# Preparation of a latent-attention kernel: order of loads, operands from PSUM, and late weights

## The chip, the cores and the metric

The program runs on the 8 cores of one Trainium2 chip, without exchange between them. The metric is device microseconds of the slowest core for one launch.

## What is computed

A layer of attention with three branches (over compressed keys, over 32 selected tokens, over all tokens) is followed by two layers of local attention with a feed-forward part. Only the start of the first layer matters here:

```python
y = _layernorm(x)                                   # 1024 tokens of 128
nq = _rms(y @ w_cq, g_qnorm)                        # query latents, 96
ckv = _rms(y @ w_ckv, g_kvnorm)                     # key/value latents, 32
k_rope = _rope(y @ w_krope / N_HEAD, cos, sin)      # 64, one for all heads
k1 = concatenate([ckv @ w_dk_nope, k_rope])
kw, vw = y @ w_wink, y @ w_winv                     # keys and values of the third branch
scores = y @ w_imp; idx = top_k(scores, 32)         # selection for the second branch
sel = y[idx]; ks, vs = sel @ w_selk, sel @ w_selv
out = (g0 * a1 + g1 * a2 + g2 * a3) @ w_proj
```

Each core takes a run of tokens of one of the two sequences and computes its last 384 queries against 1024 keys.

## The kernel before

Three stages follow each other, each a block of code for five engines: `prepare`, `latent_attention` and `later_layers`. Between two blocks all engines meet, so a stage starts when the last engine has finished the stage before. PSUM is `ps`, 8 banks of 512 words.

**prepare** works on x in 16 tiles of 128 tokens, in 4 chunks of 4 (`CH`). Chunks 0 and 1 are the core's 1024 slots; they become `y`, transposed `yT`, and everything that is projected from it. Chunks 2 and 3 are the whole sequence in its own order; they become `late["yn"]`, from which the attention selects tokens.

- SP issues chunks 0 and 1 (L148), eight `small` loads (L150), `first` (wwinv, wk; L152) and `weights` (L154: twelve pieces of wq, four of cs, res, wproj4, two of wp, iota, cs2, wselk, wselv), and waits until all weights have landed. Scalar issues ident (L260) and chunks 2 and 3 (L262).
- Vector (DVE) takes statistics of chunks 0 and 1 (L162 to L167; `var` is a TENSOR_SCALAR over 4 columns), normalises them (L173), takes the statistics of chunks 2 and 3, copies the latents from PSUM to `z` and `zq` (L193, L196), sums squares (L199, L201), forms `msq` (L203, L204), rotates the keys (L210 to L213), scales `zk` and `zqn` (L215, L216), builds two block-diagonal tiles (L225) with the eight `yn` between and behind (L173), splits off `kL1` (L231), and copies the last `V` (L233).
- Scalar (ACT) computes inverse roots (L267, L269), copies `yT` (L283), `wqnT` (L287), `wkh` (L290), squares (L292, L294), `yTh` (L300), seven `V` (L277), and `kx1`, `kH1`, `nqT`, `wq` (L307 to L316).
- GpSimd (POOL) clears the two diagonal tiles (L238) and the padding rows 96 to 127 of `qp[0]` and `kp[0]` (L243), writes ones into two rows of `qp[0]` (L245), and then computes `wkl` (L250), `yTl` (L254) and `cN` (L256).
- Tensor (PE) transposes y (L326), then weights (L333, L335), computes the latents (L342, banks 2 to 5), six of the eight value products (L352, banks 0 and 7 in turn), transposes `zk` and `zqn` (L360, L365), computes the absorbed weights (L371), and the last two values.

**latent_attention** runs a list of steps written out by hand, the same for all engines; each step on Tensor fills one of three pairs of banks. At its start SP clears the semaphores of the stage before and issues the key rows (L512), GpSimd clears the padding rows of `kp[1]` and `qp[1]` (L820, L822), Tensor multiplies the residual (L571) and the window keys (`kA`, L590 to L592), and Vector rotates these (L889, L890). L877 is the low part of the queries, from `qs` to `qs`; the transfers of `qp` wait for it. Step `wvo` (L675) is the first to read late weights. L932 closes each of the eight pairs of heads.

Of the kernel before, what the change touches and what calls it, by code (L numbers as in the profile page):

```python
# [18 lines left out]
F32 = mybir.dt.float32  # L19
# [56 lines left out]
def prepare(nc, ins, K, late, ps, S):  # L76
    NT = 2 * KT
    CH = 4
    EARLY = 6
    with ExitStack() as ctx:  # L80
        def sb(name, shape, dt=F32):
# [20 lines left out]
        z = sb("z", [P, KT, LAT])  # L102
        zq = sb("zq", [P, QT, QL])
# [17 lines left out]
        small = [(wlat[:], ins["w_lat"]), (cosn[:], ins["cos_keys"]), (cols[:], ins["cols"]), (kx1[QK:, :], ins["key_rows"]),  # L121
# [5 lines left out]
            (K["res"][:], ins["x_own"].rearrange("(t p) c -> p t c", p=P)),  # L127
            (late["wproj4"][:], w_proj.rearrange("(g p) c -> p g c", p=P)),
# [28 lines left out]
        @block.vector  # L157
        def _(dve):
# [24 lines left out]
            for c in range(2, 4):  # L183
                statistics(c)
# [20 lines left out]

            x1, x2 = z[:, :, KVL:KVL + HALF], z[:, :, KVL + HALF:LAT]
# [8 lines left out]
            dve.tensor_tensor(zk[:, :, ROPE:], z[:, :, 0:KVL], rrms[:, 0:KT].unsqueeze(2).to_broadcast([P, KT, KVL]), ALU.mult).then_inc(S("zk"), 1)  # L215
            dve.tensor_tensor(zqn[:], zq[:], rrms[:, KT:].unsqueeze(2).to_broadcast([P, QT, QL]), ALU.mult).then_inc(S("zq"), 1)  # L216

            dve.wait_ge(S("weightsT"), 1)
            dve.wait_ge(S("diag_zero"), 2)
            for n, dst in enumerate((wdk_diag, late["diag"])):  # L220
                if n:
                    normalise(2)
                for r in range(4):
                    rows = slice(32 * r, 32 * r + 32)
                    dve.tensor_copy(dst[rows, :, rows], ps[rows, 6, P * n:P * (n + 1)].rearrange("p (g d) -> p g d", g=QUADS)).then_inc(S("diag"), 1)  # L225
            normalise(3)
# [5 lines left out]
            dve.wait_ge(S("v_full"), KT)  # L232
# [1424 lines left out]
```

## Time and profile before

| | us |
|---|---|
| median of 3 runs | 482.57 (481.48 to 482.61) |
| the profiled execution's own time | 482.39 |
| its slowest core (core 1) | 480.6 |
| its fastest core (core 6) | 473.2 |
| Tensor, Vector, Scalar, GpSimd busy on core 1 | 405.2, 335.7, 219.3, 251.6 |

The span of a core goes from its first to its last instruction; the time of the execution has 1.8 us around the slowest span. Times inside the trace count from the start of the core's span. The granted clock is a share of TensorE's full speed. Tensor appears as PE (matmuls) and PEld (weight loads), and a transpose is a matmul with the identity. One matmul of 4-byte words appears as two records.

### The profile page before, as it was taken

To read this page: it belongs to the slowest core of one execution; us is meant where nothing else is said; L and a number is where in the kernel's file an instruction comes from. 1 tells how busy PE (TensorE), PEld (TensorE's weight loads), DVE (VectorE), ACT (ScalarE), POOL (GpSimd) and SP (SyncE) were. 2 spreads that over 40 slices of the span, in tenths; PEclk is the share of its full clock that TensorE was granted. 3 is DMA by queue.
4 is the path that set the end of the run, shared out by engine and by line. 5 is a ranking of instruction groups with operands and counts; after the bars stand their busy time and mean duration, and the time that the engine had idled before them with its cause. 6 is when DMAs were issued, how large, how long until landed. Compare 5 with 4: busy or idle time off the path is not lost. (4 is left out here: it accounts for less than half of the span.)

```text
span 480.6 us, 7779 instructions; the slowest of 8 cores (473.2 to 480.6 us)
## 1 busy us (share of the span) xinstructions
PE 405.2 (84%) x2541; PEld 289.6 (60%) x2541; DVE 335.7 (70%) x797; ACT 219.3 (46%) x463; POOL 251.6 (52%) x223
## 2 busy tenths in 40 slices
PE   1758596969995999999999989998998677887795
PEld 1536274747765767767667767676775334764485
DVE  7585989796869669855858957447002499769974
ACT  2552401341262325454333553353543378877964
POOL 7326000594336817849917959867897645114110
PEclk9997999997997999999999999999999789999999
DMA  7690694000055171046270064090471020001100
GB/s 200 133 204 5 142 208 109 1 0 2 2 120 110 31 159 41 1 99 133 56 162 16 2 131 101 15 206 12 97 232 24 1 57 0 1 2 33 25 0 18
DMA packets 23480, 34.76 MB, mean 72 GB/s; under 512 B 9820, under 2 KB 16486, under 8 KB 21776
## 3 DMA queue, kind: packets, MB, share of 16 engines
q1 hardware_dynamic: 22240, 33.67, 32.3%
q10 hardware_dynamic: 1200, 0.59, 0.5%
q8 instruction: 21, 0.34, 0.3%
q14 instruction: 19, 0.16, 0.1%
HBM read 10.64 MB, written 0.20 MB: 23 GB/s over the span
## 5 line engine op out<-in xcount | busy, mean ns | idle before, releaser
L850 POOL TENSOR_TENSOR psum<-psum,prs 128x712 f32<-128x712 f32 (+2 forms) x96 | 148.4, 1561 | 17.9 <-ACT prs L770 13.8
L770 ACT ACTIVATE prs<-ps 128x712 f32<-128x712 f32 (+2 forms) x128 | 89.1, 697 | 135.7 <-PE ps L624 121.6
L918 DVE TENSOR_REDUCE whole<-ps 128x1 f32<-128x768 f32 (+2 forms) x84 | 80.2, 955 | 34.5 <-PE ps L603 33.3
L847 POOL TENSOR_TENSOR psum<-prs 128x712 f32<-128x712 f32 x16 | 27.7, 1749 | 97.8 <-ACT prs L770 49.6
L622 PE MATMUL ps<-qp,kH 128*128 128x356 f32 (+1 forms) x128 | 46.9, 367 | 7.0 <-issue 2.8
L640 PE MATMUL ps<-prs,cN 128*32 128x356 f32 (+2 forms) x256 | 45.9, 443 | 1.8 <-POOL prs L836 1.7
L640 PE MATMUL ps<-prs,V 128*32 128x356 f32 (+2 forms) x256 | 45.9, 443 | 0.0
L623 PE MATMUL ps<-qp,kp 128*128 128x356 f32 (+1 forms) x128 | 41.1, 321 | 0.0
L624 PE MATMUL ps<-qp,kH 128*128 128x356 f32 (+1 forms) x128 | 41.1, 321 | 0.0
L622 PE MATMUL ps<-qp,kp 128*128 128x356 f32 (+1 forms) x128 | 41.1, 321 | 0.0
L623 PE MATMUL ps<-qp,kL 128*128 128x356 f32 (+1 forms) x128 | 41.1, 321 | 0.0
L624 PE MATMUL ps<-qp,kp 128*128 128x356 f32 (+1 forms) x128 | 41.0, 321 | 0.0
L622 PEld LDWEIGHTS ps<-qp,kH 128*128 128x128 f32 x128 | 24.6, 193 | 25.6 <-issue 11.7
L602 PE MATMUL ps<-kH,qp 96*128 96x512 f32 (+2 forms) x48 | 21.2, 443 | 9.6 <-DVE last L920 5.2
L836 POOL TENSOR_SCALAR_AFFINE_SELECT prs<-prs 128x256 f32<-128x256 f32 (+1 forms) x48 | 21.6, 449 | 13.8 <-ACT prs L770 13.6
L1365 POOL TENSOR_TENSOR f_turned<-f_turned,f_sines 128x512 f32<-128x512 f32 x12 | 15.5, 1299 | 23.1 <-DVE f_sines L1412 23.1
L932 DVE TENSOR_TENSOR tO<-ps,tO 128x356 f32<-128x356 f32 x8 | 4.2, 525 | 33.3 <-ACT tO L778 27.6
L623 PEld LDWEIGHTS ps<-qp,kL 128*128 128x128 f32 x128 | 24.9, 195 | 1.1 <-issue 0.3
L624 PEld LDWEIGHTS ps<-qp,kH 128*128 128x128 f32 x128 | 24.8, 194 | 0.0
L623 PEld LDWEIGHTS ps<-qp,kp 128*128 128x128 f32 x128 | 24.8, 194 | 0.0
L622 PEld LDWEIGHTS ps<-qp,kp 128*128 128x128 f32 x128 | 24.8, 194 | 0.0
L624 PEld LDWEIGHTS ps<-qp,kp 128*128 128x128 f32 x128 | 24.8, 193 | 0.0
(276 smaller groups left out, 942.1 us busy)
## 6 DMA issues: line engine op xcount, KB each, us to landing
kp<-ks SPq DMA_DIRECT2D x48, 256.0 KB, 5.0
qp<-qs SPq DMA_DIRECT2D x32, 192.0 KB, 3.1
qp<-qs SPq DMA_DIRECT2D x32, 96.0 KB, 3.0
wqkv<-in_w_qkv SPq DMA_DIRECT2D x1, 1536.0 KB
f_vO<-f_vN SPq DMA_DIRECT2D x10, 128.0 KB, 2.3
cs<-in_cos_slots SPq DMA_DIRECT2D x4, 256.0 KB, 6.4
wk<-in_w_wink SPq DMA_DIRECT2D x1, 768.0 KB, 9.8
wselk<-in_w_selk SPq DMA_DIRECT2D x1, 768.0 KB, 9.7
```

The source lines that it names most:

```text
L602: pe.matmul(A[:, 0, BANK - w:BANK], q, keys[:, 0:w], start=True, stop=True)
L622: pe.matmul(o, kh, ql, start=True, stop=False)
L623: pe.matmul(o, kl, qh, start=False, stop=False)
L624: mm = pe.matmul(o, kh, qh, start=False, stop=True)
L640: mm = pe.matmul(ps[row:row + 32, OUT, lo:NQ], lhsT, prs[:, nth(u, i, e) % NPR, a, lo:], start=(i == 0), stop=(i == KT - 1))
L770: act.activation(prs[:, n % NPR, :, lo:], pair(k)[:, :, lo:NQ], ACT.Exp).then_inc(free[k], 1)
L836: pool.affine_select(out=d, in_=d, pattern=[[0, 2], [1, at + P - lo]], compare_op=ALU.is_ge, fill=0.0, base=lo - at, channel_multiplier=-1 ...
L847: pool.tensor_tensor(psum[b][:, e, :, lo:], prs[:, nth(u, 0, e) % NPR, :, lo:], tile[:, :, lo:], ALU.add).then_inc(S(f"summed{e}"), 1)
L850: pool.tensor_tensor(psum[b][:, e, :, lo:], psum[b][:, e, :, lo:], tile[:, :, lo:], ALU.add).then_inc(S(f"summed{e}"), 1)
L918: dve.tensor_reduce(whole[:, n:n + 1], scores[:, 0:2 * w - P], AX.X, ALU.max).then_inc(S("open_keys"), 1)
L932: dve.tensor_tensor(tO[u % 2][:, SKIP:], ps[:, OUT, SKIP:NQ], tO[u % 2][:, SKIP:], ALU.mult).then_inc(S("out_read"), 1)
L1365: pool.tensor_tensor(turned[i][t][:], turned[i][t][:], sines[i][t][:], ALU.add).then_inc(S(f"turned_{op[1]}"), 1)
```

## The change

The first two chunks of x are followed in SP's queue by wlat, which gets a semaphore of its own, by the seven other small loads, and by chunks 2 and 3, which Scalar issued before. The tiles z and zq go: the squares (Scalar) and the rotation, zk and zqn (Vector) read the latents in PSUM through `latents`. cN moves from GpSimd to Vector, the eight yn move from Vector to GpSimd. Statistics of chunks 2 and 3 move behind the rotation. Only two values are computed ahead of the absorbed weights, and the odd ones are copied by Vector, the even ones by Scalar. Tensor computes the latents before it transposes the weights. The padding rows of all four tiles are cleared by GpSimd at the start of the attention, kp[0] first. The last seven weight loads count on a semaphore of the attention, and every reader there waits for all seven.

```diff
-    EARLY = 6
+    EARLY = 2
...
             for c in range(2):
                 sp.dma_start(x[:, chunk(c), :], x_v[:, chunk(c), :]).then_inc(S(f"x_loaded{c}"), 16)
+            sp.dma_start(wlat[:], ins["w_lat"]).then_inc(S("wlat_loaded"), 16)
             for dst, src in small:
                 sp.dma_start(dst, src).then_inc(S("small_loaded"), 16)
+            for c in range(2, 4):
+                sp.dma_start(x[:, chunk(c), :], x_v[:, chunk(c), :]).then_inc(S(f"x_loaded{c}"), 16)
...
+            for dst, src in later_weights:
+                sp.dma_start(dst, src).then_inc(A("late_weights"), 16)
             sp.wait_ge(S("weights_loaded"), WEIGHTS)
+
+        def latents(lo, hi, part=slice(2, 6)):
+            return ps[:, part, :].rearrange("p k (e n) -> p (k e) n", e=2)[:, :, lo:hi]
...
+            def values_out(t):
+                dve.wait_ge(S("odd_values"), t // 2 + 1)
+                dve.tensor_copy(V[:, t, :], ps[:, 7, :]).then_inc(S("odd_kept"), 1)
...
-            x1, x2 = z[:, :, KVL:KVL + HALF], z[:, :, KVL + HALF:LAT]
+            x1, x2 = latents(QL + KVL, QL + KVL + HALF), latents(QL + KVL + HALF, QL + LAT)
...
+            diagonal(0, wdk_diag)
+            values_out(1)
+            diagonal(1, late["diag"])
+            values_out(3)
+            for c in range(2, 4):
+                statistics(c)
+            values_out(5)
...
-            for n, tile in enumerate((K["qp"][0], K["kp"][0])):
-                pool.memset(tile[QK:].bitcast(F32), 0.0).then_inc(S("rows_cleared"), 1)
-                pool.wait_ge(S("rows_cleared"), n + 1)
-            pool.memset(K["qp"][0][QK:QK + 2].rearrange("r e a s q -> r (e a) s q")[:, :, 0, :].bitcast(F32), 1.0).then_inc(S("query_rows"), 1)
...
-            pool.wait_ge(S("rrms"), 1)
-            pool.tensor_tensor(K["cN"][:], z[:, :, 0:KVL], rrms[:, 0:KT].unsqueeze(2).to_broadcast([P, KT, KVL]), ALU.mult).then_inc(S("cN"), 1)
+            for c in range(2, 4):
+                pool.wait_ge(S("ln_rstd"), c + 1)
+                for t in range(CH * c, CH * (c + 1)):
+                    pool.tensor_scalar(late["yn"][:, t - KT, :], x[:, t, :], mv[:, t, 0:1], rstd[:, t:t + 1], ALU.subtract, ALU.mult).then_inc(S("yn_ready"), 1)
...
+            act.wait_ge(S("lat_full"), KT // 2)
+            act.activation(sqk[:], latents(QL, QL + KVL), ACT.Square).then_inc(S("squares"), 1)
+            act.activation(sqq[:], latents(0, QL)[:, KT - QT:, :], ACT.Square).then_inc(S("squares"), 1)
...
         K_DMAS, Q_DMAS = 6, 8
+        LATE_WEIGHTS = 16 * 7
...
-            key_rows(0)
-            sp.wait_ge(S("rows_cleared"), 2)
-            key_rows(1)
+            for b in range(2):
+                sp.wait_ge(S("rows_cleared"), b + 1)
+                key_rows(b)
...
                 elif op == "wvo":
                     for g in range(QUADS):
+                        if g == 0:
+                            pe.wait_ge(S("late_weights"), LATE_WEIGHTS)
...
-            for tile in (kp[1], qp[1]):
+            for n, tile in enumerate(kp + qp):
                 pool.memset(tile[QK:].bitcast(F32), 0.0).then_inc(S("rows_cleared"), 1)
-                pool.wait_ge(S("rows_cleared"), 1 if tile is kp[1] else 2)
-            pool.memset(qp[1][QK:QK + 2, :, :, HI, :].rearrange("r e a q -> r (e a) q").bitcast(F32), 1.0).then_inc(S("rows_set"), 1)
-            pool.wait_ge(S("rows_set"), 1)
+                pool.wait_ge(S("rows_cleared"), n + 1)
+            for n, tile in enumerate(qp):
+                pool.memset(tile[QK:QK + 2, :, :, HI, :].rearrange("r e a q -> r (e a) q").bitcast(F32), 1.0).then_inc(S("rows_set"), 1)
+                pool.wait_ge(S("rows_set"), n + 1)
```

On Tensor, in the preparation, before (weights, then latents, six values, then the transposes of zk):

```order
L333 MATMUL ps<-ident,wdv 128x32 x4
L335 MATMUL ps<-ident,wqn 128x96 x4
L342 MATMUL ps<-wlat,yT 128x96 x5
L342 MATMUL ps<-wlat,yT 128x192 x3
L352 MATMUL ps<-wwinv,yT 128x512 x6
L360 MATMUL ps<-ident,zk 96x128 x8
L365 MATMUL ps<-ident,zqn 96x128 x3
L371 MATMUL ps<-wdk_diag,wqnT 96x128 x4
L352 MATMUL ps<-wwinv,yT 128x512 x2
```

and now:

```order
L329 MATMUL ps<-wlat,yT 128x96 x5
L329 MATMUL ps<-wlat,yT 128x192 x3
L336 MATMUL ps<-ident,wdk 128x32 x4
L336 MATMUL ps<-ident,wdv 128x32 x4
L338 MATMUL ps<-ident,wqn 128x96 x4
L354 MATMUL ps<-ident,zk 96x128 x8
L358 MATMUL ps<-ident,zqn 96x128 x3
L348 MATMUL ps<-wwinv,yT 128x512 x2
L366 MATMUL ps<-wdk_diag,wqnT 96x128 x4
L348 MATMUL ps<-wwinv,yT 128x512 x6
```

The latents moved ahead of the weights' transposes, and six of eight value products moved to the end.

On Vector, from the last scaling to the end of the preparation, before:

```order
L215 TENSOR_TENSOR zk<-z,rrms 128x8x32
L216 TENSOR_TENSOR zqn<-zq,rrms 128x288
L225 COPY wdk_diag<-ps 32x4x32 x4
L173 TENSOR_SCALAR yn<-x,mv,rstd 128x128 x4
L225 COPY diag<-ps 32x4x32 x4
L173 TENSOR_SCALAR yn<-x,mv,rstd 128x128 x4
L231 TENSOR_TENSOR kL<-kx,kH 96x512 x2
L233 COPY V<-ps 128x512
```

and now:

```order
L222 TENSOR_TENSOR zqn<-ps,rrms 128x288
L223 TENSOR_TENSOR cN<-ps,rrms 128x256
L187 COPY wdk_diag<-ps 32x4x32 x4
L191 COPY V<-ps 128x512
L187 COPY diag<-ps 32x4x32 x4
L191 COPY V<-ps 128x512
L170 BN_STATS stats<-x 128x6 x4
L173 BN_AGGR mv<-stats 128x2 x4
L175 TENSOR_SCALAR var<-mv 128x4
...
L191 COPY V<-ps 128x512
L235 TENSOR_TENSOR kL<-kx,kH 96x512 x2
L191 COPY V<-ps 128x512
```

The eight yn left, and four copies of V, cN and the statistics of two chunks stand there.

## Rows read from the trace of the kernel before

**Rows 1.** Spans of the cores and their mean granted TensorE clock.

```profile
core 1: 480.6 us, clock 0.961
core 3: 479.0 us, clock 0.957
```

**Rows 2.** Core 1 in order of time, 3.5 to 14 us: start, duration, engine, line.

```profile
4.29 0.87 DVE L162 BATCH_NORM_STATS2 stats<-x 128x6 f32<-128x128 f32 x4 [1.07 <-DMA x<-in_x]
4.66 3.51 POOL L243 MEMSET kp<- 32x4096 f32 x1
...
5.48 2.71 DVE L167 TENSOR_SCALAR var<-mv 128x4 f32<-128x4 f32 x1
7.29 0.91 DVE L162 BATCH_NORM_STATS2 stats<-x 128x6 f32<-128x128 f32 x4
...
11.86 0.60 ACT L283 ACTIVATE yT<-ps 128x512 f32<-128x512 f32 x1 [0.30 <-PE ps L326]
```

**Rows 3.** Core 1 in order of time, 14 to 28 us.

```profile
16.22 4.31 PE L342 MATMUL ps<-wlat,yT 128*128 128x96 f32 x16
...
18.02 3.72 POOL L250 TENSOR_TENSOR wkl<-wk,wkh 128x512 fp32r<-128x512 f32 x3 [8.43 <-ACT wkh L290]
...
22.00 0.43 SPq L154 DMA_DIRECT2D res<-in_x_own  x1
...
22.50 0.16 DVE L204 TENSOR_SCALAR msq<-ssq 128x3 f32<-128x3 f32 x1
...
22.91 0.42 DVE L211 TENSOR_TENSOR rb<-z,cosn 128x256 f32<-128x256 f32 x1
...
23.75 2.67 POOL L254 TENSOR_TENSOR yTl<-yT,yTh 128x512 fp32r<-128x512 f32 x2 [2.01 <-ACT yTh L300]
23.82 1.48 DVE L210 TENSOR_TENSOR ra<-z,cosn 128x256 f32<-128x256 f32 x1
...
27.85 1.08 PE L360 MATMUL ps<-ident,zk 128*96 128x128 f32 x8 [0.19 <-DVE zk L215]
```

**Rows 4.** Core 1 in order of time, 28 to 50 us, across the stages' border.

```profile
29.36 1.12 DVE L173 TENSOR_SCALAR yn<-x,mv,rstd 128x128 f32<-128x128 f32 x4
...
34.12 0.69 DVE L233 COPY V<-ps 128x512 f32<-128x512 f32 x1
36.90 3.51 POOL L820 MEMSET kp<- 32x4096 f32 x1 [9.72 <-POOLq L80]
...
40.46 2.65 POOL L820 MEMSET qp<- 32x3072 f32 x1
...
41.16 1.23 DVE L889 TENSOR_TENSOR ks<-ps,cs 128x1024 f32<-128x1024 f32 x1 [6.34 <-PE ps L592]
...
43.17 1.38 POOL L822 MEMSET qp<- 2x1536 f32 x1
...
46.48 1.05 PE L675 MATMUL ps<-wproj,diag 128*128 128x128 f32 x8
...
48.49 0.95 DVE L877 TENSOR_TENSOR qs<-qs 128x768 fp32r<-128x768 f32 x1
```

**Rows 5.** Core 1: SP's longest wait (total, times, longest), and res's landing.

```profile
SPq L80 <- DMA wselv<-in_w_selv: 9.5, 1, 9.5
...
DMA to landing us min/median/max: 8.5/8.5/8.5
```

**Rows 6.** Core 3 in order of time, the start of the attention.

```profile
33.85 3.51 POOL L820 MEMSET kp<- 32x4096 f32 x1 [7.58 <-POOLq L80]
...
37.28 1.23 DVE L889 TENSOR_TENSOR ks<-ps,cs 128x1024 f32<-128x1024 f32 x1 [3.72 <-PE ps L592]
```

**Rows 7.** L932 on core 3, then core 1: count, ns min/median/max, first and last start.

```profile
L932 DVE TENSOR_TENSOR tO<-ps,tO x8: 518/528/529, 134.4 to 368.2; 128x356 f32<-128x356 f32 x8
L932 DVE TENSOR_TENSOR tO<-ps,tO x8: 518/528/529, 138.2 to 371.7; 128x356 f32<-128x356 f32 x8
```

**Rows 8.** Core 1 by stretch: PE, PEld, DVE, ACT, POOL busy, granted clock, DMA share, GB/s.

```profile
36.00:37.00 1.00, 0.06 (x1) 0.09 (x1) 0.00 (x0) 0.00 (x0) 0.10 (x1) 0.50 0.00 0
```

More of the change, by code:

```diff
@@ L120, in prepare @@
         w_proj = ins["w_proj"]
-        small = [(wlat[:], ins["w_lat"]), (cosn[:], ins["cos_keys"]), (cols[:], ins["cols"]), (kx1[QK:, :], ins["key_rows"]),
+        small = [(cosn[:], ins["cos_keys"]), (cols[:], ins["cols"]), (kx1[QK:, :], ins["key_rows"]),
                  (causal[:], ins["causal"]), (wqn[:], ins["w_dq_nope"]), (wdk[:], ins["w_dk_nope"]), (wdv[:], ins["w_dv"])]
@@ L214, in _ @@
             dve.wait_ge(S("rrms"), 1)
[L215 to L226, printed above, removed]
+            dve.tensor_tensor(zk[:, :, ROPE:], latents(QL, QL + KVL), rrms[:, 0:KT].unsqueeze(2).to_broadcast([P, KT, KVL]), ALU.mult).then_inc(S("zk"), 1)
+            dve.tensor_tensor(zqn[:], latents(0, QL)[:, KT - QT:, :], rrms[:, KT:].unsqueeze(2).to_broadcast([P, QT, QL]), ALU.mult).then_inc(S("zq"), 1)
+            dve.tensor_tensor(K["cN"][:], latents(QL, QL + KVL), rrms[:, 0:KT].unsqueeze(2).to_broadcast([P, KT, KVL]), ALU.mult).then_inc(S("cN"), 1)
+            diagonal(0, wdk_diag)
[5 more added lines that the diff above has]
+            values_out(5)
             for c in range(2):
@@ L260, in _ @@
             act.dma_start(ident[:], ins["ident"]).then_inc(S("ident_loaded"), 16)
-            for c in range(2, 4):
-                act.dma_start(x[:, chunk(c), :], x_v[:, chunk(c), :]).then_inc(S(f"x_loaded{c}"), 16)
             act.preload_act_table_set("natural_log_exp_and_others")
@@ L316, in _ @@
             act.activation(wq[0:QL, :, 3, :], ps[0:QL, 2, :].rearrange("l (g n) -> l g n", n=P), ACT.Copy).then_inc(S("wq"), 1)
-            for t in range(EARLY, KT - 1):
+            for c in range(2, 4):
+                root_of_variance(c)
+            for t in range(4, KT, 2):
                 values_out(t)
@@ L328, in _ @@
                     mm.then_inc(S("yT_full"), 1)
+            pe.wait_ge(S("wlat_loaded"), 16)
+            for t in range(KT):
+                if t % CH == 0:
+                    pe.wait_ge(S("yT"), t // CH + 1)
+                lo, at = 0 if t >= KT - QT else QL, BANK // 2 * (t % 2)
+                mm = pe.matmul(ps[:, 2 + t // 2, at + lo:at + QL + LAT], yT[:, P * t:P * (t + 1)], wlat[:, lo:QL + LAT], start=True, stop=True)
+                if t % 2:
+                    mm.then_inc(S("lat_full"), 1)
             pe.wait_ge(S("small_loaded"), SMALL)
@@ L336, in _ @@
             mm.then_inc(S("weightsT"), 1)
-            for t in range(KT):
-                if t % CH == 0:
-                    pe.wait_ge(S("yT"), t // CH + 1)
-                lo, at = 0 if t >= KT - QT else QL, BANK // 2 * (t % 2)
-                mm = pe.matmul(ps[:, 2 + t // 2, at + lo:at + QL + LAT], yT[:, P * t:P * (t + 1)], wlat[:, lo:QL + LAT], start=True, stop=True)
-                if t % 2:
-                    mm.then_inc(S("lat_full"), 1)
             def values(t):
@@ L348, in values @@
                     pe.wait_ge(S("first_loaded"), 16 * len(first))
+                if t == 1:
                     pe.wait_ge(S("wqnT"), 1)
                 if t >= 2:
[L351 to L355 removed]
+                    pe.wait_ge(S("odd_kept" if t % 2 else "even_kept"), t // 2)
+                pe.matmul(ps[:, 7 * (t % 2), :], yT[:, P * t:P * (t + 1)], wwinv[:], start=True, stop=True).then_inc(S("odd_values" if t % 2 else "even_values"), 1)
             pe.wait_ge(S("zk"), 1)
[L358 removed]
+            pe.wait_ge(S("zq"), 1)
+            pe.wait_ge(S("cN"), 1)
             for t in range(KT):
@@ L366, in _ @@
             mm.then_inc(S("nq_full"), 1)
+            for t in range(EARLY):
+                values(t)
             pe.wait_ge(S("diag"), 4)
```

77 lines of the change are left out of this document (33 added, 44 removed).

## The prediction

> **What bounds the kernel now.** Read the spans of the cores first: core 1 is the slowest at 480.6 us, core 3 follows at 479.0 [rows 1]. The change touches only the preparation and the first work of the attention, so the next view is core 1 in order of time from 0 to 50 us, and what to look for is who is late at the point where all engines meet between the two stages. Vector's last preparation work, the copy of V, ends at 34.12 + 0.69 = 34.81; the attention starts only at 36.90 [rows 4]. In between stands SP, which sat 9.5 us in its wait for wselv, the last weight [rows 5]. So on core 1 the transfers end the preparation, with Vector 2 us behind them. On core 3 the attention starts at 33.85, 3 us earlier [rows 6]. The meeting point therefore differs between cores, and the kernel's time is that of the slowest.
>
> Next, why Vector ends at 34.8. Three things in its chain are waits. First, the 4-column TENSOR_SCALAR var starts at 5.48 and takes 2.71 us, until 8.19: the moment GpSimd's memset of kp ends (4.66 + 3.51 = 8.17) [rows 2]. Second, x's second chunk is seen only at 7.29 [rows 2], with the last two chunks travelling beside it; Tensor then has yT complete at 12.46 [rows 2], but starts the latents at 16.22, behind twelve weight transposes that need the last small load [rows 3]. Third, the rotation's products of two SBUF operands take 0.42 us alone and 1.48 us while GpSimd subtracts yTl (from 23.75 on) [rows 3].
>
> **What goes, on the chain to the latents.** GpSimd's memsets of qp, kp and qp's ones leave the preparation, so var takes some 0.17 (5.48 + 0.17 = 5.65; 0.16 is what msq's three columns took [rows 3]). x's first two chunks no longer share with the last two; I take the second chunk's landing as 5.7, bounded by 7.29 from above. Statistics of that chunk cost as much as from 4.29 to 5.65, 1.36 us: 7.0. Eight normalisations at 0.28 (four yn took 1.12 [rows 4]) end at 9.2; the transposes trail by 0.4 and the second copy of yT adds 0.6 [rows 2]: 10.3 against 12.46. The latents' sixteen matmul instructions took 4.31 us [rows 3]; they now need only yT and wlat and begin behind yT's first half at 9.4: 13.7 against 20.53. That is 6.8 us. The weights' transposes follow in Tensor's queue, from 13.7 to about 15.8, when the small loads, now at 14.5 at the latest and with 0.5 MB less ahead of them, are there; nobody on Vector's chain waits for them before wdk_diag.
>
> **Squares and rotation from PSUM.** Seven copies (z, zq) go. From the last latent at 20.53 to the second msq's end at 22.66 [rows 3] were 2.1 us, copies and squares overlapping; now both squares wait for the last latent, so I keep 2.0 of it: msq at 15.7. Rotation: six operations at 0.42 are 2.5 us, 18.2. Its four products have one SBUF operand, so the 1.06 us that each of two lost does not come back; the two sums still have two, and one may meet wkl's subtraction (GpSimd's three, 3.72 us together [rows 3], now from about 17.8), 1 us at most. Then zk, zqn and cN, moved here from GpSimd, 0.42 each: 19.5. Tensor's transposes of zk start there instead of at 27.85 [rows 3]: 8.3 us earlier.
>
> **The tail, where most of this is given back.** From 27.85 to Vector's end at 34.81 took 7.0 us [rows 3, 4]. Out go eight yn, two times 1.12 [rows 4]. In come three more copies of V at 0.69 [rows 4], 2.1, and the statistics of chunks 2 and 3, two times 1.36, 2.7, which formerly lay in Vector's idle time before the latents. Vector also waits for Tensor's first odd values: behind eleven transposes (1.08 us for eight [rows 3], so 1.5) and two value matmuls of about 0.5 they come at 22.0, and wdk_diag is done at 20.7: 1.3 us. Together 7.0 - 2.2 + 2.1 + 2.7 + 1.3 = 10.9, so Vector ends at 30.4. Scalar runs beside it and is no later: the six values left for the tail go alternately to it and Vector.
>
> GpSimd now ends with eight yn. They wait for inverse roots, which Scalar computes only behind eight copies (V, kx1 and kH1 twice, V, nqT, wq) from 21.6 on: at 0.7 each, about V's 0.69, 27.2, say 27.3, when Vector's statistics are just there too. The trace has no TENSOR_SCALAR on GpSimd. Its TENSOR_TENSOR costs 1.24 for 512 columns [rows 3], so 0.31 for 128 in proportion is one end; the full 1.24 would be the far end. I take 0.45 (proportion plus a fixed part): 3.6 us, 30.9. Below 0.31 there is no gain, since Vector's 30.4 stands.
>
> **The transfers.** SP now waits only up to res, though the seven late loads are issued before that wait. res was issued at 22.00 and took 8.5 us [rows 5]: 30.5, which is 6 us before wselv (36.4, where the 9.5 us of waiting end). SP's queue gets the two x chunks that Scalar's had, two issues of 0.5 us, and their bytes ahead of wq: I add 1 us, 31.5. Bounds: 29.5 if the shorter start brings all forward, 33 if the twelve wq issues stall longer. So the attention starts on core 1 at 31.6 instead of 36.90: 5.3 us earlier. On core 3 it is compute that ends last (30.9 plus 0.3): 31.2 instead of 33.85 [rows 6], 2.7 us earlier.
>
> **In the attention.** Tensor's first Vector customer, L889, starts 4.26 us after the stage on core 1, since the granted clock stood at 0.50, the lower level (1.2 of 2.4 GHz), at the first matmul [rows 4, 8]; on core 3 the distance was 3.43 [rows 6]. With values spread thinly over the tail I expect the lower level on all cores: 0 on core 1, 0.8 us back on core 3. Were the clock high throughout, the seven matmuls in between would take about half of those 4.26 us: a gain of 2.
>
> GpSimd's memsets there double from 7.5 to 15.1 us (twice 3.51, 2.65 and 1.38 [rows 4]). What waits: SP's key rows, for two kp memsets (7.1 us) instead of one of kp and one of qp (6.2), and behind them the qp transfers, which ask for Vector's work until 13 us after the start; hidden. rows_set's first reader is the row of maxima that follows all of pair 0's reductions, which Vector has not begun when L877 runs; hidden. The new waits for late weights stand in Tensor's and Vector's queues; the first is wvo, L675 now at 46.48 [rows 4], 9.6 us after the start, so at 41.2; the weights land at about 36.5 as before, plus at most 2. Hidden, with 2.7 us of cover. Tensor's whole queue stands behind that wait if the cover goes.
>
> **One unknown price** is Vector work beside these memsets. L877, two SBUF operands, started at 48.49, 11.6 us after the stage [rows 4], when GpSimd was idle; now qp1 is being cleared until 12.5. Nearest rows: L889 is also a TENSOR_TENSOR, beside kp's memset, and took its usual 1.23; BN_STATS at 7.29 took 0.91 [rows 2, 4]. The var TENSOR_SCALAR was held [rows 2], and the two-SBUF products beside a GpSimd subtraction were held [rows 3]. I take 0, since the instruction is of L889's kind, and 1.8 us as the upper bound (12.5 + 0.95 instead of 11.6).
>
> The Trainium skill, SBUF — State Buffer, section "Who interferes with whom", says that a Vector instruction with two SBUF inputs contends with a GpSimd one that reads SBUF and not with one that only writes, while a tensor_scalar in its two-port mode is held by either. The trace agrees for var and for the products beside yTl; no run here yet shows a two-SBUF instruction beside a memset. By that rule the upper bound would be nothing.
>
> **The sum.** Core 1: 480.6 - 5.3 = 475.3. Core 3: 479.0 - 2.7 + 0.8 = 477.1. Core 3 becomes the slowest. From the start of its last L932 it took 479.0 - 368.2 = 110.8 us, core 1 only 480.6 - 371.7 = 108.9 [rows 1, 7]; that is 1.9 us which another execution may not have. I keep them, as the three timed runs of before lie within 1.2 us. The profiled execution took 482.39 with a slowest span of 480.6, so 1.8 lie around it: 477.1 + 1.8 = 478.9, and the median was 0.2 above the profiled run: **479.0 us**, 3.6 below.
>
> **Rivals.**
> (a) More gain: core 3's late 2 us are absent, or the clock stays high at the stage's start: 475.3 + 2.0 = 477.3, or with both 475.5. For it: only one core of the two shows the loss. Against: the sparse tail of Tensor. 14%.
> (b) The memsets hold Vector: L877 and with it qp's first transfers come up to 1.8 us late, and L899 loses a little: 479.0 + 1.8 = 480.8. For it: the row of var. Against: L889, BN_STATS. 10%.
> (c) The change doesn't bring the early stage start: SP's issues stall among wq with x's last chunks ahead, res lands at 33 to 34. Core 1 then starts at 33.6 and ends at 477.3, core 3 at 479.5; 481.4. 8%.
> (d) Slower. GpSimd's yn ends the preparation. At 1.24 us each, the price of a 512-column subtraction, eight last from 27.3 to 37.2, core 3 starts at 37.5, 3.7 late, plus 0.8: 483.5 + 2.0 = 485.5. The point: core 3 ties with today's 480.6 when it starts at 34.6, 0.88 us each; above 1.07 us the kernel is slower by more than 0.3%. Against it: 128 columns are a quarter of that row's. 5%.
> The forecast holds 63%.
>
> **Numbers.** The range takes in (a), (b) and (c) and the bounds of the transfers: 475.5 to 481.5. A measurement of this kernel can tell about 0.3% (1.4 us) from no change. Faster than 481.1: the forecast, (a) and (b), less 0.03 for (b)'s margin of only 0.3 us, 0.84; within: (c) and those 0.03, 0.11; slower: (d), 0.05.
>
> **What would show it.** Right: var near 0.17 at 5.5; latents begun before 10 and done before 14; the products at 0.42; zk's transposes at 19 to 20; SP released by res; the stage starting on all cores between 30.5 and 32; L877 at 0.95. Wrong: a wait for x chunk 1 beyond 6; GpSimd's yn as the last work, over 0.6 us each; SP last at 33 or more; a wait for late weights in front of wvo; Vector's L877 longer than 1.5 beside a memset; or Vector idle in the tail for odd values by more than 1.3 us, the step that I trust least.

## The result, and the profile after

The changed kernel takes 486.26 us in the median (484.43 to 493.43), the kernel before 482.57 beside it: ratio 1.0089, 95% interval 1.0060 to 1.0119. A second measurement gave 1.0080 (1.0053 to 1.0108). It is slower by some 4 us, where 3.6 us less were forecast. In some executions two to six cores show a lower mean granted clock than the 0.95 of the others (0.90 to 0.92, here cores 2 and 3; 0.85 to 0.86 on two cores of the one that took 493.43 us, which the ratio leaves out), so below I go by core 1, by means over the eight cores, and where it matters by the cores at 0.94 or more.

Spans and clocks of the cores, after ([rows 1] before):

```profile
core 1: 481.7 us, clock 0.950
core 3: 480.2 us, clock 0.902
core 4: 483.5 us, clock 0.943
```

Core 1 of after in order of time, 5 to 17 us (start, duration, engine, line, operation, idle time before it and its releaser):

```profile
6.04 0.17 DVE L175 TENSOR_SCALAR var<-mv 128x4 f32<-128x4 f32 x1
9.83 3.87 PE L329 MATMUL ps<-wlat,yT 128*128 128x96 f32 x16
...
15.35 0.16 DVE L212 TENSOR_SCALAR msq<-ssq 128x3 f32<-128x3 f32 x1
15.43 0.42 DVE L216 TENSOR_TENSOR ra<-ps,cosn 128x256 f32<-128x256 f32 x1
```

The first half went as computed: var took 0.17 us (2.71 in [rows 2]), the latents ran from 9.83 to 13.70 (forecast: done at 13.7), msq was there at 15.5 (forecast 15.7). The same core, 17 to 41 us:

```profile
19.05 1.91 PE L354 MATMUL ps<-ident,zk 128*96 128x128 f32 x8 [4.25 <-DVE cN L223]
21.40 2.84 PE L348 MATMUL ps<-wwinv,yT 128*128 128x512 f32 x4
24.27 0.69 DVE L191 COPY V<-ps 128x512 f32<-128x512 f32 x1 [4.22 <-PE ps L348]
27.48 0.86 DVE L170 BATCH_NORM_STATS2 stats<-x 128x6 f32<-128x128 f32 x4
29.40 6.93 POOL L253 TENSOR_SCALAR yn<-x,mv,rstd 128x128 f32<-128x128 f32 x8 [4.99 <-ACT rstd L264]
30.59 1.28 DVE L235 TENSOR_TENSOR kL<-kx,kH 96x512 fp32r<-96x512 f32 x2
33.25 0.69 DVE L191 COPY V<-ps 128x512 f32<-128x512 f32 x1 [1.39 <-PE ps L348]
36.63 7.08 POOL L823 MEMSET kp<- 32x4096 f32 x2 [0.31 <-POOLq L80]
36.67 1.33 PE L566 MATMUL ps<-res,ident 128*128 128x384 f32 x2 [3.46 <-PEq L80]
40.58 1.23 DVE L893 TENSOR_TENSOR ks<-ps,cs 128x1024 f32<-128x1024 f32 x1 [6.63 <-PE ps L587]
```

Transposes of zk start at 19.05, 8.8 us earlier than in [rows 3]. Vector ends at 33.94, only 0.9 us earlier than in [rows 4]. GpSimd ends at 36.33, and the attention starts 0.3 us behind it, at 36.63; before it was 36.90. On every core of after the start lies 0.3 us behind the last yn. What Tensor did on core 1, by stretch (stretch, length, busy share of PE, PEld, DVE, ACT, POOL, granted clock, DMA share, GB/s):

```profile
15.00:16.00 1.00, 0.00 (x0) 0.00 (x0) 0.97 (x5) 0.75 (x3) 0.00 (x0) 1.00 0.57 102
17.00:18.00 1.00, 0.00 (x0) 0.00 (x0) 0.97 (x4) 0.47 (x1) 0.00 (x0) 0.50 0.12 19
19.00:21.00 2.00, 1.95 (x10) 1.88 (x11) 0.96 (x4) 0.21 (x1) 2.00 (x3) 0.50 0.54 84
21.00:24.00 3.00, 3.00 (x7) 1.52 (x6) 0.00 (x0) 0.65 (x2) 3.00 (x3) 0.61 0.71 137
```

And GpSimd's yn, from the view of its line on core 1 (count, ns min/median/max, first and last start):

```profile
L253 POOL TENSOR_SCALAR yn<-x,mv,rstd x8: 787/788/1496, 29.4 to 35.5; 128x128 f32<-128x128 f32 x8
```

Tensor was idle from 14.8 to 19.05 and then worked at 0.50, the lower of its two levels (1.2 of 2.4 GHz): eight transposes took 1.91 us instead of 1.08 [rows 3]. One yn costs 0.788 us on GpSimd. The longest, 1.496, began at 30.96, while Vector subtracted kL (30.59 to 31.87).

SP's longest waits in the preparation on core 1 (total, times, longest), in answer to [rows 5]:

```profile
SPq L80 <- PEq L80: 6.6, 1, 6.6
...
SPq L80 <- DMA res<-in_x_own: 2.5, 1, 2.5
```

SP now waits for res until 29.8 and then 6.6 us for the engines. The transfers are no longer the end. In the attention, core 1:

```profile
43.77 5.37 POOL L823 MEMSET qp<- 32x3072 f32 x2
...
45.78 1.16 PE L672 MATMUL ps<-wproj,diag 128*128 128x128 f32 x8
...
47.91 0.95 DVE L881 TENSOR_TENSOR qs<-qs 128x768 fp32r<-128x768 f32 x1
```

The product of two SBUF operands, the low part of the queries (L877 before, L881 now), takes its 0.95 us beside a memset that runs until 49.1.

### The profile page after: what moved, and what is told of

It is laid out like the page before. It is cut to its first block and busy times, and to the rows that moved or that the text cites. A ratio compares the mean times of both kernels' runs of the same rounds, so it can differ in the third digit from the quotient of the medians.

```text
span 483.5 us, 7772 instructions; the slowest of 8 cores (474.9 to 483.5 us)
## 1 busy us (share of the span) xinstructions
PE 409.4 (85%) x2541; PEld 293.8 (61%) x2541; DVE 330.0 (68%) x786; ACT 216.8 (45%) x460; POOL 257.6 (53%) x230
## 5 line engine op out<-in xcount | busy, mean ns | idle before, releaser
L922 DVE TENSOR_REDUCE whole<-ps 128x1 f32<-128x768 f32 (+2 forms) x84 | 80.2, 955 | 34.4 <-PE ps L598 33.2
L1372 POOL TENSOR_TENSOR f_turned<-f_turned,f_sines 128x512 f32<-128x512 f32 x12 | 15.5, 1296 | 23.4 <-DVE f_sines L1419 23.4
L936 DVE TENSOR_TENSOR tO<-ps,tO 128x356 f32<-128x356 f32 x8 | 4.2, 526 | 33.4 <-ACT tO L781 27.7
L597 PE MATMUL ps<-kp,qp 96*128 96x512 f32 (+2 forms) x48 | 21.6, 449 | 5.4 <-DMA kp<-ks 3.1
L617 PEld LDWEIGHTS ps<-qp,kp 128*128 128x128 f32 x128 | 25.1, 196 | 0.0
L618 PEld LDWEIGHTS ps<-qp,kp 128*128 128x128 f32 x128 | 25.1, 196 | 0.0
```

The costliest lines, as they stand in the source:

```text
L597: pe.matmul(A[:, 0, BANK - w:BANK], q, keys[:, 0:w], start=True, stop=True)
L617: pe.matmul(o, kh, ql, start=True, stop=False)
L618: pe.matmul(o, kl, qh, start=False, stop=False)
L922: dve.tensor_reduce(whole[:, n:n + 1], scores[:, 0:2 * w - P], AX.X, ALU.max).then_inc(S("open_keys"), 1)
L1372: pool.tensor_tensor(turned[i][t][:], turned[i][t][:], sines[i][t][:], ALU.add).then_inc(S(f"turned_{op[1]}"), 1)
```

## The experiments

Theory G: GpSimd's eight yn, begun late and slow, end the preparation. Rival A: the loss lies in the attention (doubled memsets, late waits). The table gathers all runs. Start, distance from it to the first ks (L889, L893 after) and rest from there to the end of the span are means over the eight cores of one profile. Some profiles have cores at a lower granted clock (e8 six, e6 four, e10 four, after two), which can lengthen their rest: in e8 those six have 443.6 us, the other two 436.9. The last column is therefore an estimate from more executions: the mean span of all cores at 0.94 or more in the timed executions, less the profile's start and distance.

| kernel | ratio to before (95%) | ends the preparation | start | to first ks | rest | rest, estimate |
|---|---|---|---|---|---|---|
| before | 1 | transfers on 6 cores, Vector on 2 | 34.7 | 3.8 | 438.5 | 438.6 |
| e9, before again | 0.998 (0.995–1.002) | transfers on 7 cores | 35.9 | 3.9 | 437.4 | 437.6 |
| e12 | 0.998 (0.995–1.002) | transfers on 7 cores | 35.3 | 3.8 | 437.6 | 437.6 |
| e7 | 1.000 (0.998–1.003) | Vector | 34.4 | 3.5 | 440.1 | 439.9 |
| e8 | 0.998 (0.996–1.000) | Vector | 34.0 | 3.2 | 441.9 | 439.9 |
| after | 1.009 (1.006–1.012) | GpSimd | 36.0 | 3.9 | 440.1 | 440.8 |
| e10, after again | 1.008 (1.005–1.011) | GpSimd | 36.3 | 3.9 | 441.4 | 441.4 |
| e3 | 1.009 (1.006–1.012) | GpSimd, transfers on core 3 | 36.9 | 3.9 | 438.8 | 440.2 |
| e4 | 1.013 (1.009–1.017) | GpSimd | 38.5 | 3.9 | 440.9 | 440.4 |
| e1 | 0.999 (0.996–1.001) | Vector | 33.3 | 2.5 | 440.1 | 440.5 |
| e2 | 1.002 (0.999–1.004) | Vector, transfers on core 5 | 34.3 | 2.4 | 440.7 | 441.1 |
| e11 | 0.997 (0.994–1.001) | Vector | 33.4 | 2.3 | 440.9 | 440.7 |
| e5 | 1.000 (0.996–1.003) | GpSimd, transfers on core 0 | 31.8 | 3.7 | 439.8 | 440.2 |
| e6 | 0.993 (0.990–0.996) | Vector, transfers | 30.7 | 2.3 | 441.6 | 440.1 |

**e1: the statistics of chunks 2 and 3 early.** On Vector they go ahead of the squares, their roots on Scalar likewise; yn stays on GpSimd.

```diff
             dve.tensor_copy(K["identr"][:], ident[:]).then_inc(S("masks"), 1)
+            for c in range(2, 4):
+                statistics(c)
...
             values_out(3)
-            for c in range(2, 4):
-                statistics(c)
             values_out(5)
```

> The changed kernel with the statistics of x's chunks 2 and 3 on Vector ahead of the squares (where Vector idled 2.6 us on core 1) and their inverse roots on Scalar early; GpSimd's eight yn still stand behind wkl and yTl. Theory G (GpSimd's eight yn, 0.79 to 0.87 us each and begun only at 29.4, end the preparation at 36.3): yn begins at about 24.4, ends at 31.3, the attention starts on core 1 at 31.5 to 32 instead of 36.63, and the time falls by 4 to 5 us, to about 481.5. Rival A (the loss lies in the attention: doubled memsets, waits, clock): the stage starts earlier but the time stays within 1 us of 486. Rival D (res's transfer, landed at 29.8, is what counts next): the start moves no further than to about 30.2, which this run cannot reach.

Measured: 481.48 us, ratio 0.9987 (0.9964 to 1.0009). Core 1 in order of time:

```profile
18.14 1.31 DVE L221 TENSOR_TENSOR zk<-ra,rb 128x256 f32<-128x256 f32 x1
20.63 1.91 PE L354 MATMUL ps<-ident,zk 128*96 128x128 f32 x8 [6.73 <-DVE cN L225]
24.23 6.23 POOL L253 TENSOR_SCALAR yn<-x,mv,rstd 128x128 f32<-128x128 f32 x8
26.05 0.69 DVE L191 COPY V<-ps 128x512 f32<-128x512 f32 x1 [4.42 <-PE ps L348]
32.46 0.69 DVE L191 COPY V<-ps 128x512 f32<-128x512 f32 x1
33.44 7.08 POOL L823 MEMSET kp<- 32x4096 f32 x2 [2.98 <-POOLq L80]
33.48 0.88 PE L566 MATMUL ps<-res,ident 128*128 128x384 f32 x2 [1.05 <-PEq L80]
35.79 1.23 DVE L893 TENSOR_TENSOR ks<-ps,cs 128x1024 f32<-128x1024 f32 x1 [2.63 <-PE ps L587]
```

GpSimd ends at 30.46, and Vector's last V (33.15) takes over, so the stage starts at 33.44 here and not at the 31.5 to 32 expected. The mean start falls by 2.7 to 3 us against after, and the distance to the first ks by another 1.4: Tensor had worked until 1.05 us before the stage and kept the higher level. That returns what after had lost.

**e2: the eight yn on Vector,** ahead of values_out(7).

```diff
+            normalise(2)
+            normalise(3)
             values_out(7)
...
-            for c in range(2, 4):
-                pool.wait_ge(S("ln_rstd"), c + 1)
-                for t in range(CH * c, CH * (c + 1)):
-                    pool.tensor_scalar(late["yn"][:, t - KT, :], x[:, t, :], mv[:, t, 0:1], rstd[:, t:t + 1], ALU.subtract, ALU.mult).then_inc(S("yn_ready"), 1)
```

> The changed kernel with the eight yn back on Vector, ahead of the last copy of V. Theory G: GpSimd is done at 24.4, Vector's eight cost 2.2 us, of which 1.4 lie in its wait for the last value; Vector ends near 34.8 on core 1, the attention starts at 35.1 instead of 36.6, the time falls by about 1.5 us. Rival A: time as the changed kernel's.

Measured: 482.36 us, ratio 1.0015 (0.9991 to 1.0039). Core 1:

```profile
33.34 2.13 DVE L181 TENSOR_SCALAR yn<-x,mv,rstd 128x128 f32<-128x128 f32 x8
35.40 0.68 DVE L192 COPY V<-ps 128x512 f32<-128x512 f32 x1
36.36 7.08 POOL L822 MEMSET kp<- 32x4096 f32 x2 [12.11 <-POOLq L80]
38.69 1.23 DVE L892 TENSOR_TENSOR ks<-ps,cs 128x1024 f32<-128x1024 f32 x1 [2.62 <-PE ps L586]
```

On Vector the eight cost 2.13 us, 0.27 each, a third of GpSimd's price. My expectation was too small (1.5 us less, measured some 4) and for a reason it had not named: the start of core 1 hardly moves (36.36 for 36.63), but the distance to the first ks falls here as well, from 3.9 to 2.4 us in the mean. Two independent ways of taking GpSimd off the end give back 4.8 (e1) and 4.0 us (e2) against the 486.3 of e3 (below), timed beside them. The profiles add up to the same: 3.5 us of start and 1.4 of distance for e1, 2.6 and 1.4 for e2. G holds: GpSimd at the end costs 4 to 5 us, and without it the changed kernel is level with before. It is not why the gain is missing altogether: e1 starts 1.4 to 2.6 us earlier than before and has its first ks 1.3 to 1.4 sooner after that, and its time is the same, since behind the first ks e1 and e2 carry some 2 to 3 us more, as after does.

**e3: the late weights awaited in the preparation as well.**

```diff
             sp.wait_ge(S("weights_loaded"), WEIGHTS)
+            sp.wait_ge(A("late_weights"), 16 * len(later_weights))
```

> The changed kernel with SP also waiting for the seven late weights at the preparation's end; what the attention waits for stays as changed. Theory G: they land at 35.7 on core 1, before GpSimd is done at 36.3, so the start of the attention and the time stay as they are, within 1 us: the late wait is worth nothing in this order. Rival: if transfers still decided on some core, that core starts later by up to 1 us.

Measured: 486.32 us, ratio 1.0087 (1.0057 to 1.0117), as after. On seven cores GpSimd still ends last; only on core 3 (GpSimd 35.07, start 37.48) do the transfers. With GpSimd at the end, awaiting the weights later bought nothing.

**e4: the memsets of qp0 and kp0 back in the preparation,** to their place of before (and the attention's loops and waits with them).

```diff
             pool.memset(late["one1"][:], 1.0).then_inc(S("one1"), 1)
+            for n, tile in enumerate((K["qp"][0], K["kp"][0])):
+                pool.memset(tile[QK:].bitcast(F32), 0.0).then_inc(S("rows_cleared"), 1)
+                pool.wait_ge(S("rows_cleared"), n + 1)
```

> The changed kernel with the padding rows of qp0 and kp0 cleared in the preparation again. Theory G with the held var: the 4-column TENSOR_SCALAR lasts again until the memset of kp ends (8.2), the front chain and with it GpSimd's yn come 1 to 2 us later, the attention starts at about 38 and the time rises by 1 to 2 us. Rival A: the memsets in the attention cost Vector something, so the time falls.

Measured: 488.69 us, ratio 1.0130 (1.0088 to 1.0173). Core 1:

```profile
4.66 3.51 POOL L246 MEMSET kp<- 32x4096 f32 x1
5.80 2.39 DVE L175 TENSOR_SCALAR var<-mv 128x4 f32<-128x4 f32 x1
...
31.32 6.92 POOL L260 TENSOR_SCALAR yn<-x,mv,rstd 128x128 f32<-128x128 f32 x8 [6.50 <-ACT rstd L271]
```

The memset holds var for 2.39 us, and everything behind it, yn too, comes some 2 us later (29.40 in after). The time is 2.4 us above that of e3, timed beside it, though the intervals of the two ratios overlap, and the mean start 1.6 us later. So clearing the rows in the attention earned some 2 us in this company, and no cost of Rival A's memsets shows.

**e7: only the late weights, on the kernel before.** The seven loads keep their place in SP's queue; the waits stand in the attention as in after.

```diff
+            for dst, src in later_weights:
+                sp.dma_start(dst, src).then_inc(A("late_weights"), 16)
             sp.wait_ge(S("weights_loaded"), WEIGHTS)
...
                 elif op == "wvo":
+                    pe.wait_ge(S("late_weights"), LATE_WEIGHTS)
```

> The kernel before with one part of the change: the seven late weights are still issued by SP in the same order, but awaited in the attention instead of at the preparation's end. On core 1, where SP's wait for wselv ended last (36.4, Vector at 34.8), the attention starts at about 35 instead of 36.9; on cores like 3, where compute ended last, nothing moves. Mean start 34.7 of before falls by 0.3 to 1 us; time 0 to 1.5 us under before, ratio 0.997 to 1.000. The rival (this part costs, through the new waits in Tensor's and Vector's queues) expects a wait ahead of wvo and a ratio over 1.003.

Measured: 483.49 us, ratio 1.0004 (0.9980 to 1.0028). The preparation did what was meant: on all eight cores the start now lies 0.3 us behind Vector (core 1: V ends at 33.65, start 33.94). Yet no time came back. Behind the first ks this kernel takes 440.1 us, before 438.5 and 437.4. Part of it can be seen by stretch on core 1, first in before:

```profile
279.00:280.00 1.00, 0.59 (x12) 0.10 (x4) 0.85 (x2) 0.48 (x1) 1.00 (x2) 1.00 0.00 0
```

and in e7:

```profile
279.00:280.00 1.00, 1.00 (x5) 1.00 (x5) 0.06 (x1) 0.81 (x2) 0.00 (x0) 0.55 1.02 222
280.00:281.00 1.00, 1.00 (x5) 1.00 (x5) 0.47 (x1) 0.33 (x1) 0.00 (x0) 0.50 0.92 184
```

Tensor runs at the lower level for 3.4 us near 280 there, on five of the eight cores. Just before it Tensor had been idle for 1.76 us, but before has the same gap, 1.73 us, and no lower level behind it. Taken over all fourteen profiles, this stretch between 200 and 365 us appears on none of the 24 cores of before, e9 and e12, and on 59 of the 88 cores of the kernels with the late waits. The time from the fifth to the sixth L932 prices it: 34.8 us in the mean with it (34.1 to 35.2), 33.5 without (33.2 to 33.7). That is 1.3 us on two cores of three, 0.9 in the mean, of some 2 us that the late waits come with.

**e8: late weights and memsets, on the kernel before.** The edit of e7, and the memsets moved as in after:

```diff
             pool.memset(late["one1"][:], 1.0).then_inc(S("one1"), 1)
-            for n, tile in enumerate((K["qp"][0], K["kp"][0])):
-                pool.memset(tile[QK:].bitcast(F32), 0.0).then_inc(S("rows_cleared"), 1)
...
-            for tile in (kp[1], qp[1]):
+            for n, tile in enumerate(kp + qp):
                 pool.memset(tile[QK:].bitcast(F32), 0.0).then_inc(S("rows_cleared"), 1)
```

> The kernel before with two parts of the change: late weights awaited in the attention, and the clearing of qp0 and kp0 by GpSimd moved there. GpSimd isn't last in the preparation here (Vector scales yn), so the 7.5 us of memsets it is rid of should only free the var TENSOR_SCALAR of core 1 (2.71 us to 0.17) and start Vector's chain up to 1 us earlier: starts 0 to 1 us before e7_only_late_weights, time 0 to 1 us under it. If the doubled memsets in the attention hold Vector or delay the key rows, the time is over e7's by 1 us or more with starts no later.

Measured: 481.47 us, ratio 0.9978 (0.9958 to 0.9997), Vector last on all cores, mean start 34.0. **e12: only the memsets,** the same edit without e7's.

> The kernel before with one part of the change: GpSimd's clearing of qp0 and kp0 moved into the attention, weights still awaited as before. var no longer held (2.71 to 0.17 us). On cores where wselv's landing ends the preparation nothing is gained; elsewhere up to 0.5 us, so mean start 34 to 34.7 and ratio 0.997 to 1.000. If the doubled memsets in the attention cost anything, the ratio is over 1.002 with starts no later.

Measured: 482.44 us, ratio 0.9984 (0.9949 to 1.0020); on core 1 Vector is freed at 5.5 (var 0.17), then waits 2.52 us for x's second chunk, and ends as before. The mean start, 35.3, lies above the 34 to 34.7 expected, between the two profiles of before. Neither part makes the kernel slower in total.

**e9 and e10: both kernels again,** with no edit.

> The kernel before, unchanged, as a second profile and a second set of times: how far a mean start of the attention (34.7) and the stretch from first ks to the end move between executions of one kernel. Ratio 1.000 within 0.003; mean start 34.2 to 35.2; distance from the start to L889 3.3 to 4.1 in the mean. If the stretch behind the first ks is again 438.5 us on a mean undisturbed core and not 440 to 441 as in all the variants, part of the change costs 1 to 2 us inside the attention; if it comes out at 440, it was the spread of one profile.

> The changed kernel, unchanged, on the same chip and in the same call as the variants below. Theory G expects ratio 1.006 to 1.010, mean start 35.7 to 36.5, GpSimd's yn last on all cores. If the ratio falls to 1.003 or lower, the first measurement had a part that belonged to its chip.

Measured: 0.9983 (0.9945 to 1.0021) and 1.0080 (1.0053 to 1.0108). The mean start of before moves by 1.2 us between two executions (35.9 lies outside the 34.2 to 35.2 expected), since the landing of wselv decides it; that of after by 0.3. The rest behind the first ks was 437.4 for before (438.5 the first time) and 441.4 for after (440.1).

**e5: values 0 and 1 into Tensor's idle time,** on top of e1.

```diff
+            for t in range(EARLY):
+                values(t)
             pe.wait_ge(S("zk"), 1)
...
             mm.then_inc(S("nq_full"), 1)
-            for t in range(EARLY):
-                values(t)
```

> Changed kernel with chunks 2 and 3's statistics and roots early (as in e1_stats_early) and, in addition, value matmuls 0 and 1 ahead of the transposes of zk on Tensor, in the stretch from about 14.8 to 19 us where Tensor stood idle. Theory G (GpSimd's yn was the end; behind it stood Vector's 4.4 us wait for the first odd values, and Tensor at the lower clock after its idle stretch): Vector's wait before V falls from 4.4 us to under 1.5, Vector ends near 30 instead of 33.15 on core 1, GpSimd still ends at about 30.5, and the attention starts at about 31 on most cores (33.3 in e1); time 479.0 to 480.5, ratio to the kernel before 0.994 to 0.997. Rival T (the transfers of res end the preparation once compute is early): starts stay at 32 to 33, SP is the last releaser, time within 0.5 us of e1's 481.5. Rival C (TensorE's clock, not the stage's start, decides the rest): starts fall by 2 us but the time stays at 481 to 482.

Measured: 482.68 us, ratio 0.9995 (0.9964 to 1.0027). Core 0:

```profile
17.73 3.78 PE L348 MATMUL ps<-wwinv,yT 128*128 128x512 f32 x4 [3.03 <-DMA wk<-in_w_wink]
22.19 0.69 DVE L191 COPY V<-ps 128x512 f32<-128x512 f32 x1
24.78 7.22 POOL L253 TENSOR_SCALAR yn<-x,mv,rstd 128x128 f32<-128x128 f32 x8
29.88 0.69 DVE L191 COPY V<-ps 128x512 f32<-128x512 f32 x1
32.60 1.15 PE L566 MATMUL ps<-res,ident 128*128 128x384 f32 x2 [2.76 <-PEq L80]
36.35 1.22 DVE L893 TENSOR_TENSOR ks<-ps,cs 128x1024 f32<-128x1024 f32 x1 [5.78 <-PE ps L587]
```

Vector's wait for the first odd value is gone and the mean start falls by 1.5 us, but the time doesn't follow. GpSimd is last again (here, on core 0, res lands right behind it at 32.15), Tensor stood idle for 2.76 us before the stage and begins it at the lower level: 3.8 us to the first ks on this core, 2.4 on core 1 behind 1.94 us idle. Over the eight cores the distance gives back 1.2 of the 1.5 us. My forecast of 479 to 480.5 missed for that; it is what Rival C stated. Part may also be the cores at a lower clock in these executions: the cores at 0.94 or more have a mean span of 475.8 us against 477.3 in before timed beside it, and 476.3 against 476.9 in e1.

**e6: chunk 2's yn before wkl as well, on top of e5. e11: the same on top of e1,** without the values.

```diff
+            pool.wait_ge(S("ln_rstd"), 2 + 1)
+            for t in range(CH * 2, CH * (2 + 1)):
+                pool.tensor_scalar(late["yn"][:, t - KT, :], x[:, t, :], mv[:, t, 0:1], rstd[:, t:t + 1], ALU.subtract, ALU.mult).then_inc(S("yn_ready"), 1)
             for n in range(3):
                 pool.wait_ge(S("wkh"), n + 1)
```

> As e5_values_before_transposes, but GpSimd scales chunk 2 (four yn at 0.79 us) before it subtracts wkl instead of behind yTl. Theory G: GpSimd's last yn then ends about 3 us earlier, near 27.5 to 28; the attention's start is set by Vector or by res's landing near 30: starts 30 to 31, up to 1 us before e5, time 478.5 to 480. If the four yn delay wkl and with it kx1, Scalar's copies and the last V, the starts equal e5's or are up to 1 us later.

> Changed kernel with statistics and roots of chunks 2 and 3 early (e1_stats_early) and chunk 2's yn on GpSimd ahead of wkl, but values 0 and 1 left behind the transposes of zk. It separates the two parts of e6_yn_half_early. If Vector, with its 4.4 us wait for the first odd values, was what held e1 (its V7 ended at 33.15 on core 1), this changes nothing against e1: mean start 33 to 33.5, ratio 0.997 to 1.001. If GpSimd held most cores in e1, starts fall to about 31.5 and the ratio to 0.995 or less. Vector as the last engine should leave TensorE's clock high at the stage's start, distance to L889 2.3 to 2.6 us.

Measured: e6 480.23 us, ratio 0.9930 (0.9902 to 0.9958); e11 481.83 us, 0.9971 (0.9937 to 1.0006). e6, core 1:

```profile
13.35 3.13 POOL L245 TENSOR_SCALAR yn<-x,mv,rstd 128x128 f32<-128x128 f32 x4 [11.53 <-ACT rstd L266]
24.95 3.12 POOL L255 TENSOR_SCALAR yn<-x,mv,rstd 128x128 f32<-128x128 f32 x4
30.25 0.69 DVE L191 COPY V<-ps 128x512 f32<-128x512 f32 x1
31.23 7.08 POOL L825 MEMSET kp<- 32x4096 f32 x2 [3.15 <-POOLq L80]
33.58 1.22 DVE L895 TENSOR_TENSOR ks<-ps,cs 128x1024 f32<-128x1024 f32 x1 [2.63 <-PE ps L589]
```

GpSimd is done at 28.07, Vector ends last at 30.94, and every core has its first ks 2.3 to 2.4 us after the start. In e11 Vector's end decides as in e1 (mean start 33.4 for 33.3), so yn early is worth nothing measurable alone. Only both together gain, and e6 beats both kernels: 2.4 us under before, 1.5% under after by their ratios, just above the 478.5 to 480 expected. It starts at 30.7 in the mean, a little before the 31.2 to 31.6 that the prediction gave the change itself.

## Why the prediction was wrong

**Right.** These steps came as forecast: var freed; x's second chunk seen in time; latents before 10 and done before 14; products at 0.42; zk's transposes at 19.05 (forecast 19.5); SP released by res, at 29.8 (forecast 31.5, so this term erred to the safe side); no visible wait in front of wvo; L877's successor at 0.95, so rival (b) is refuted; the lower level at the stage's start, 3.95 us to the first ks.

**Failed, GpSimd's price.** I took 0.45 us for a yn between ends of 0.31 and 1.24. It is 0.788, and 0.87 in the mean on core 1, since one met Vector's kL. Eight last 6.93 instead of 3.6: 3.3 us. Scaling a 512-column subtraction in proportion was not borne out; the price lies inside the two ends, nearer to their middle (0.78) than to the 0.45 I took.

**Failed, the begin of yn,** 29.40 instead of 27.3: 2.1 us. Vector's statistics end late because Vector waited 4.22 us for the first odd value, not 1.3. That is the step I had named as least trusted. Two terms in it were wrong. One is a price: I took about 0.5 us for a value product, but the trace of before has two of them (four records) in 1.88 us, with the clock at its higher level:

```profile
30.33 1.88 PE L352 MATMUL ps<-wwinv,yT 128*128 128x512 f32 x4
```

The other is Tensor's clock. In before six values filled Tensor's time while Vector squared and rotated; the change moves them behind the transposes, and that opened a gap of 4.25 us, after which Tensor worked at the lower level. From the first transpose of zk to the end of the second value passed 5.2 us (19.05 to 24.24). I had 2.5; at the higher level, by the rows of before, it would have been 3.3 (1.4 for the eleven transposes, 1.88 for the values). So 0.8 us are the price, and 1.9 the clock. Vector was itself ready 0.65 us sooner than forecast, at 20.05, which lengthens its wait, and the transposes began 0.45 sooner, which shortens it. With two later waits (0.76 and 1.39) Vector's tail took 33.94 - 19.05 = 14.9 us, not 10.9. So even with a cheap yn Vector would have ended near 33.9 and not at 30.4; e1 and e2, where Vector is last (33.3 and 34.3 in the mean start), show what then comes out: together with the dearer attention below, no measurable difference from before.

Together 5.4 us: GpSimd ends at 36.33 instead of 30.9. Of the 7.3 us between the forecast and the measured time, the start accounts for 4.6 (core 3: 35.84 instead of 31.2) to 5.0 (core 1: 36.63 instead of 31.6); the rest lies behind it. This is rival (d), to which I gave 5%. Its mechanism, GpSimd's yn at the end, is what happened, but not by its price alone: it asked for 0.88 us each from 27.3 to be level with before and 1.07 to be slower, and eight in 6.93 us from 27.3 would have ended at 34.2. It took the late begin, which (d) did not have. That its 485.5 us, worked out at 1.24 each, lie close to the measured 486.3 is luck.

**Failed, the attention as cost-free.** The mean start of after is only 0.9 us later than that of before (36.2 against 35.3, two profiles each), and the mean span, over all runs that the ratios rest on, is 4.2 us longer (481.2 and 481.7 against 476.9 to 477.5); over the cores at 0.94 or more it is 4.0. Some 3 us of that lie behind the first ks. By the table's estimate all kernels with the late waits in the attention have 439.9 to 441.4 us there, all without have 437.6 to 438.6. e7 shows about 2 us with that part alone, of which the stretch at the lower level near 280 is 0.9. I had priced the new waits by whether anybody would be seen waiting; nobody is. Why the waits come with that stretch is open. The transfers that now run beside the stage's first work are hardly the cause: in e3 they are awaited first, and by the estimate it has 440.2 us all the same.

A second place belongs to the kernels built on after. Between the third and the fourth L932 they take 35.2 to 35.7 us, before, e9, e12, e7 and e8 take 34.8 to 35.1. On all their cores one 12-column TENSOR_TENSOR of Vector (top_of, L928 before) lasts 0.46 to 0.57 us there instead of 0.17 and begins 0.36 later, and Tensor's transpose waits for it. Only e2, which has the eight yn in Vector's stream again, has it at 0.17 (and 35.2 to 35.4 us for the stretch). e8 has the attention of after and doesn't show it, so something in the preparation brings it; what, is open too. With 0.6 us for this and 1.0 for the stretch near 280 (12 of 16 cores in the two profiles of after), some 1.4 of after's 3 us are left that no run assigns.

**The slowest core.** Core 3's late 2 us of [rows 7] did not come back as a term; core 1 of after has 445.1 from start to end, core 3 444.4. This choice moved the forecast by less than 2 us. (The sum as written adds up to 479.1, not 479.0.)

**The range.** It took in (a) to (c) and left (d) outside; it ended below the time of a kernel that simply kept its start, and both unknowns of the GpSimd term (start and price) pointed the same way.

The Trainium skill, SBUF — State Buffer, section "Who interferes with whom", says that a Vector instruction with two SBUF inputs does not contend with a GpSimd instruction that only writes, and that one in a two-port mode, as a tensor_scalar can be, does contend with GpSimd. The runs agree: the two-SBUF product beside a memset took 0.95 us, and the var TENSOR_SCALAR took 2.39 beside one in e4 and 0.17 without.

## What to carry to other kernels

Work that moves to another engine is priced by a row of that engine and that operation, or the plan must hold at the dear end of the bound; and the engine gets a start time from what releases it, where 2.1 of GpSimd's 5.4 us lay. Price the work that stays from its own rows too: the value products stood in the trace at 0.94 us each. Ask of every step moved what its engine does just before and after: a gap opened in Tensor's work can be paid in its clock, by the preparation's tail as well as by the next stage's first matmuls. When two engines are nearly level at a stage's end, relieving one gives nothing (e11) or little (e5); relieve both (e6).

## What the hardware showed that I had not expected

- One 128x128 TENSOR_SCALAR with two per-partition operands: 0.788 us on GpSimd, 0.27 on Vector (e2: 2.13 for eight). Beside Vector's subtraction of two SBUF operands one took 1.496: such a pair slows GpSimd's side too; Vector's zk<-ra,rb took 1.31 beside wkl in e1, 0.42 without.
- The distance from the stage's start to the first ks goes with how long Tensor had been idle, but not by that alone. Over the 112 cores of the fourteen profiles it is 2.3 to 2.7 us wherever Tensor had been idle for 1.94 us or less (1.05 in e1), and in after, behind 3.0 to 3.6 us, 3.8 to 4.0. In between the same gap gives either: behind 2.92 to 2.94 us e7 and e8 have cores with 2.3 and cores with 4.3. And on core 1 of e12 Tensor kept the higher level behind 3.75 us:

```profile
35.90 0.88 PE L564 MATMUL ps<-res,ident 128*128 128x384 f32 x2 [3.75 <-PEq L80]
```

- Waits in which nobody is seen waiting still went with some 2 us more behind them (e7); part of it appeared 240 us later, as 3.4 us at Tensor's lower level.
